# A graph and mixer network of two layers: the one-hot of each edge tile made by Pool ahead of its gather, in place of a zeroed tile

## The edit

In place of the zeroed tile and the wait for it, Pool makes the one-hot of the tile whose gather it is about to issue, and does not wait for it. TensorE waits for a count of tiles in place of a count of groups. VectorE makes only the shift matrices. Layer 0 had one operation for the six one-hots of a group and has six now, on Pool; layer 1 had one for each tile already. The six gathers of group 0 in layer 0 are issued bare (`alone=True`), and their one-hots are made at the start of the next stage.

```diff
--- before.py
+++ after.py
@@ -288,7 +288,7 @@
             for r, n in enumerate(HEAD_SPANS):
                 pool.memset(widths[:, r:r + 1], float(n)).then_inc(made, 1)
             pool.wait_ge(stored, NG * 16)
-            edge_sums.gather(pool, 0)
+            edge_sums.gather(pool, 0, alone=True)
 
         @block.vector
         def _(dve):
@@ -615,9 +615,7 @@
         self.onehot = m.sb("onehot", [P, self.ring * GE * W]) if onehot is None else onehot
         self.shift = m.sb("shift", [P, self.ring * P])
         self.span = m.sb("span", [P, 2 * width])
-        self.rest = m.sb("rest", [P, P])
         self.partial = m.ps("partial", [P, 512])
-        self.paused = m.sem("paused")
         self.gathered, self.featured = ([m.sem(f"{n}{k}") for k in range(ring)] for n in ("gathered", "featured"))
         self.counting, self.marked, self.shifted, self.used, self.moved, self.stored = (
             m.sem(n) for n in ("counting", "marked", "shifted", "used", "moved", "stored"))
@@ -643,17 +641,25 @@
     def held(self, g):
         return self.span[:, (g % 2) * self.width:(g % 2 + 1) * self.width]
 
-    def gather(self, pool, g):
+    def gather(self, pool, g, alone=False):
         if g >= self.ring:
             pool.wait_ge(self.used, g - self.ring + 1)
         to, w = self.slot(self.message, g, self.width), self.width
-        for n, k in enumerate(self.tiles(g)):
+        for k in self.tiles(g):
             t = self.place(g) + k
-            pool.memset(self.rest[:, :], 0.0).then_inc(self.paused, 1)
-            pool.wait_ge(self.paused, self.place(g) - HEAD + n + 1)
+            if not alone:
+                self.mark_tile(pool, g, k)
             pool.indirect_dma_start(out=to[:, k * w:k * w + D], out_offset=None, in_=self.table,
                                     in_offset=bass.IndirectOffsetOnAxis(ap=self.edges.src[:, t:t + 1], axis=0))\
                 .then_inc(self.gathered[g % self.ring], 16)
+
+    def mark_tile(self, pool, g, k):
+        e, t, hot = self.edges, self.place(g) + k, self.slot(self.onehot, g, W)[:, k * W:(k + 1) * W]
+        if self.weighted:
+            ins = pool.tensor_scalar(hot, e.node[:, 0:W], e.rel[:, t:t + 1], e.weight[:, t:t + 1], ALU.is_equal, ALU.mult)
+        else:
+            ins = pool.tensor_scalar(hot, e.node[:, 0:W], e.rel[:, t:t + 1], None, ALU.is_equal)
+        ins.then_inc(self.marked, 1)
 
     def features(self, sp, g):
         if g >= self.ring:
@@ -680,24 +686,14 @@
     def mark(self, dve, g):
         if g >= self.ring:
             dve.wait_ge(self.used, g - self.ring + 1)
-        e, hot = self.edges, self.slot(self.onehot, g, W)
-        if self.weighted:
-            for k in self.tiles(g):
-                t = self.place(g) + k
-                ins = dve.tensor_scalar(hot[:, k * W:(k + 1) * W], e.node[:, 0:W], e.rel[:, t:t + 1], e.weight[:, t:t + 1],
-                                        ALU.is_equal, ALU.mult)
-            ins.then_inc(self.marked, 1)
-        else:
-            dve.tensor_tensor(hot.rearrange("p (k n) -> p k n", n=W), e.node[:, 0:W].unsqueeze(1).to_broadcast([P, GE, W]),
-                              e.rel[:, self.place(g):self.place(g) + GE].unsqueeze(2).to_broadcast([P, GE, W]), ALU.is_equal)\
-                .then_inc(self.marked, 1)
+        e = self.edges
         if g:
             dve.tensor_scalar(self.slot_shift(g), e.apart[:, :], e.step[:, g:g + 1], None,
                               ALU.is_equal).then_inc(self.shifted, 1)
 
     def products(self, pe, g):
-        pe.wait_ge(self.marked, g + 1)
         tiles = self.tiles(g)
+        pe.wait_ge(self.marked, g * GE + len(tiles))
         pe.wait_ge(self.gathered[g % self.ring], (g // self.ring * GE + len(tiles)) * 16)
         if self.edge_rows is not None:
             pe.wait_ge(self.featured[g % self.ring], (g // self.ring + 1) * 16)
@@ -944,6 +940,8 @@
         @block.gpsimd
         def _(pool):
             head.number(pool)
+            for k in edge_sums.tiles(0):
+                edge_sums.mark_tile(pool, 0, k)
             for g in range(groups[0] + 1, groups[-1] + AHEAD + 1):
                 edge_sums.gather(pool, g)
```

## What the kernel has to compute

```python
def _L0_gnn_ref(feat, edge_feat, weight, bias, src, dst):
    out_deg = segment_sum(ones, src)
    feat_n = feat * maximum(out_deg, 1.0)[:, None] ** -0.5
    agg_h = segment_sum(feat_n[src], dst)
    agg_e = segment_sum(edge_feat, dst)
    rst = concatenate([agg_h, agg_e], 1) @ weight
    ...

xn = _layernorm(x)
x = x + _L0_gnn_ref(xn, edge_attr_64, ..., src, dst) + _L0_mix_ref(xn[None], ...)[0]
x = x + _L0_ffn_ref(_layernorm(x)[None], ...)[0]
xn = _layernorm(x)
x = x + _L1_gnn_ref(xn, src, dst, edge_weight, ...) + _L1_mix_ref(xn[None], ...)[0]
x = x + _L1_ffn_ref(_layernorm(x)[None], ...)[0]
```

## Where the time went without the edit

| | us |
|---|---|
| median of 3 runs | 2233.9 |
| lowest to highest | 2229.12 to 2237.0 |
| time of the profiled execution | 2238.09 |
| its span | 2236.0 |
| products of the groups, layer 0 | 97.4 to 570 |
| products of the groups, layer 1 | 1276.5 to 1757 |

### Profiler output for the unedited kernel

The page is one execution under the profiler, slowest core; times in us unless marked ns, Lnnn a source line. Parts: engine busy times, 40 slices in busy tenths (PEclk is TensorE's granted clock), DMA queues, the critical chain, the costliest instruction groups (busy, mean ns, idle before and its releaser), DMA issues. The chain is left out here.

```text
span 2236.0 us, 35585 instructions
## 1 busy us (share of the span) xinstructions
PE 1813.0 (81%) x10583; PEld 1416.9 (63%) x10584; DVE 1252.3 (56%) x3264; ACT 710.3 (32%) x1624; POOL 1063.8 (48%) x1571
## 2 busy tenths in 40 slices
PE   7499688677385999999965998769988766799976
PEld 5266465444263999999962566536666653688865
DVE  6664787876375444444458658634443385334446
ACT  4222434333441111112127931123222131233324
POOL 0687887787120222222220648888888100454442
PEclk9999898889696999999986999969999987899998
DMA  7555554444453011010123324343334408212224
GB/s 231 147 147 137 140 133 130 124 127 131 155 199 122 27 36 33 31 37 30 35 58 122 104 79 132 105 111 109 114 114 116 122 23 337 85 64 64 65 71 139
DMA packets 171242, 239.50 MB, mean 107 GB/s; under 512 B 74146, under 2 KB 139262, under 8 KB 168693
## 3 DMA queue, kind: packets, MB, share of 16 engines
q0 software_dynamic: 42336, 112.74, 17.9%
q1 hardware_dynamic: 116884, 113.45, 15.6%
q10 hardware_dynamic: 11904, 11.96, 1.7%
HBM read 184.86 MB, written 56.12 MB: 108 GB/s over the span
## 5 line engine op out<-in xcount | busy, mean ns | idle before, releaser
L654 POOL DMA_INDIRECT agg_message<-table,edges_src x638 | 635.5, 996 | 177.7 <-POOL agg_rest L652 172.1
L2821 PEld LDWEIGHTS ex_p_h<-ex_xT,ex_own_up 128*128 128x128 f32 (+1 forms) x2464 | 281.2, 192 | 2.7 <-issue 1.3
L2821 PE MATMUL ex_p_h<-ex_xT,ex_own_up 128*128 128x128 f32 (+1 forms) x2464 | 281.9, 276 | 1.0 <-DVE ex_xT L2872 1.0
L652 POOL MEMSET agg_rest<- 128x128 f32 x638 | 143.5, 225 | 170.8 <-DMA table<-layer_XN 75.0
L2780 POOL DMA_INDIRECT ex_x<-moe_in,route_token_at x58 | 57.4, 990 | 311.7 <-PE ex_p_x L2811 242.2
L2876 DVE COPY ex_own_up<-moe_up 128x1280 f32 x114 | 100.5, 883 | 168.6 <-PE ex_p_h L2821 167.8
L713 PE MATMUL agg_partial<-agg_message,moe_up 128*64 128x321 f32 x638 | 119.9, 517 | 77.1 <-issue 56.3
L2946 POOL DMA_INDIRECT ex_x<-moe_in,route_token_at x66 | 64.5, 978 | 172.7 <-PE ex_p_x L2977 93.0
L2864 ACT ACTIVATE ex_gate_h<-ex_p_h 128x640 f32<-128x640 f32 x56 | 39.5, 706 | 315.2 <-PE ex_p_h L2821 315.2
L3017 ACT COPY ex_own_up<-moe_up 128x1024 f32 x66 | 69.0, 1047 | 209.4 <-PE ex_p_h L2990 168.9
L725 ACT COPY agg_span<-agg_partial 128x321 f32<-128x321 f32 (+1 forms) x108 | 43.2, 400 | 272.8 <-PE agg_partial L717 253.3
(11 more groups left out here) (666 smaller groups left out, 3749.0 us busy)
## 6 DMA issues: line engine op xcount, KB each, us to landing
moe_up<-in_f_w SPq DMA_DIRECT2D x8, 1386.0 KB, 20.2
agg_message<-in_edge_rows SPq DMA_DIRECT2D x54, 192.0 KB, 3.9
agg_message<-table,edges_src POOLq DMA_INDIRECT x638, 2.8
sums<-agg_span SPq DMA_DIRECT2D x107, 80.2 KB
moe_up<-in_f_w SPq DMA_DIRECT2D x4, 2048.0 KB, 13.6
moe_down<-in_f_w SPq DMA_DIRECT2D x4, 2048.0 KB, 31.1
sums<-agg_span SPq DMA_DIRECT2D x107, 64.0 KB
moe0b_down<-in_f_w SPq DMA_DIRECT2D x8, 768.0 KB, 9.5
```

The lines of the kernel that those rows point to most:

```text
L652: pool.memset(self.rest[:, :], 0.0).then_inc(self.paused, 1)
L654: pool.indirect_dma_start(out=to[:, k * w:k * w + D], out_offset=None, in_=self.table, in_offset=bass.IndirectOffsetOnAxis(ap=self.edges.s ...
L2821: return pe.matmul(to, own_up[:, o:o + n], xT[:, k * D + c * P:k * D + (c + 1) * P], start=(c == 0), stop=(c == 1))
```

## A guess before measuring

Pool's round of gathers was taken to pace both graph stretches. Shortening it by 0.19 us frees 61 us a layer, of which 30 and 15 us arrive: 2233.9 - 45 = 2189 us, range 2135 to 2238 us.

## Measured

New time over old: 1.086, so slower.

The changed kernel takes 2428.0 us (median of 8 runs, 2425.8 to 2429.1) against 2235.1 us for the kernel before beside it: ratio 1.086, 95% interval 1.085 to 1.0874. It is slower by 193 us.

What follows compares the result with a forecast made beforehand.

Steps and rivals of the forecast that it cites:

- That Pool sets the pace: Both graph stretches: Pool's round, about 1.49 us a tile over 638 tiles, paces them; Pool hardly ever waits for a buffer.
- Two terms of the forecast round: Pool's round per tile: one-hot 0.30 us plus gather 0.996 us makes 1.30 us, 0.19 us less, 61 us a layer.
- The price of the one-hot: Pool's 128x64 one-hot, estimated at 0.30 us from a 304 ns select and VectorE's 315 ns; no row had this form.
- That memset and wait would give back 0.49 us: Pool's round: without the 225 ns memset and about 270 ns wait, only the 996 ns gather and the one-hot remain.
- How much of a shorter round would reach the time: Of 61 us in each layer, 30 us arrive in layer 0 and 15 us in layer 1, where TensorE is nearly full.
- The strongest way to the other side: Pool's one-hot takes 0.65 us or more beside busy VectorE; round grows 0.16 us, about 2270 us; slower had chance 0.16.
- That VectorE's relief would help: VectorE loses its one-hots, in layer 1 319 x 0.315 = 100 us, partly on its chain.

## Afterwards

### Why the prediction was wrong

The prediction gave 2189 us, a gain of 45 us, with a round of Pool 0.19 us shorter in both layers. Measured was a loss of 193 us.

**Main cause.** Pool's round, one step for each of 638 edge tiles, sets the length of both graph stretches, and the change made it longer instead of shorter: 1.45 to 1.71 us in layer 0 and 1.45 to 1.84 us in layer 1 (medians of gather to gather). The stretches grew by 72 and 121 us, together the 193 us of the result. A kernel in which Pool made the same one-hots into a tile that nothing reads, with VectorE and TensorE left as they were, took 2441.4 us against 2234.6 us. So it is the time on Pool that costs, not the hand-over.

**That Pool sets the pace: right.** With memset and wait taken out and nothing put in, the kernel fell from 2234.6 to 2162.7 us. Pool hardly waited for TensorE before (14.8 us in the whole of both stretches), and in the changed kernel no wait of its gathers or one-hots is put down to TensorE.

**Two terms of the forecast round failed,** what the one-hot costs and what memset and wait give back. The forecast change of the round was -0.19 us and the measured one +0.26 and +0.39 us. Of this miss the give-back makes about 0.29 us in both layers, and the price of the one-hot 0.17 us in layer 0 and 0.30 us in layer 1.

**The price of the one-hot, put at 0.30 us: wrong.** It took 0.47 us with one column operand and 0.60 us with two (medians), 0.50 and 0.667 us on average. The estimate came from a 128x128 select of 304 ns on Pool and from VectorE's 315 ns for the one-hot of layer 1. Neither is a measure of it. With VectorE idle a Pool comparison of 64 columns took 369 ns with a constant, 440 ns with a column operand and 576 ns with two operations and two column operands, and 599 ns for 128 columns with one: twice the time of the select of the same size.

**That memset and wait would give back 0.49 us: wrong too.** The prediction took the round without them for the gather's length, 0.996 us on average. Bare gathers of 0.95 us (median) do not follow each other at 0.95 us but at 1.25, since 0.30 us pass between them. Memset and wait together are as long as 0.49 us, but some 0.29 us of that lay in a gap that is there without them. The pause cost 0.20 us a round. The one-hot cost its full length on top of 1.25: 1.25 + 0.47 = 1.72 (1.71 measured), 1.25 + 0.60 = 1.85 (1.84 measured). With a one-hot ahead of it the gap is 0.17 us, but the gather is longer by 0.08 us and 0.03 to 0.04 us stand before the next one-hot, which makes up for it. Either error was enough by itself to lose the gain. An estimate of 0.30 us put on the right base gives 1.55 us, slower than 1.45. The right price in the prediction's own sum gives 0.47 + 0.996 = 1.47 us in layer 0, next to no change from its 1.49 us, and 1.60 us in layer 1, slower.

**How much of a shorter round would reach the time** was put at 30 of 61 us in layer 0 and 15 of 61 us in layer 1. The change could not test this, as the round grew. With memset and wait alone taken out, 0.20 us a round or 64 us a layer, the stretches shortened by 38 and 39 us, so layer 1 was put too low. Of a longer round nearly all arrives: 83 and 124 us of rounds became 72 and 121 us of stretch.

**The strongest way to the other side** was named with its mechanism, a one-hot of 0.65 us or more; it was near in layer 1 and too high in layer 0. Its fixed part for each column operand stood on no row; measured later, one such operand in place of a constant cost 71 ns. Its time of 2270 us was far too low for two reasons. It counted a growth of 0.16 us a round, on the same wrong base, where 0.26 and 0.39 us came. And 0.16 us over 638 rounds is 102 us, of which it let 36 us reach the time without a reason.

**That VectorE's relief would help: small.** VectorE's busy time over the span fell by 89 us. The kernel with unused one-hots on Pool, in which VectorE kept all its own, was 13 us slower than the changed kernel. Most of that was again time on Pool: its one-hots were 13 us longer in all, by their averages, with VectorE's own one-hots beside them. In these stretches VectorE was 52 to 68% busy before, and of TensorE's idle time ahead of the groups' products only 8.5 us were put down to VectorE's one-hots.

**The collisions between Pool and VectorE** are a minor part. Over the two stretches of the changed kernel one-hots more than 0.15 us above their median came 47 times, 26 us in excess in all, most of that time beside a VectorE operation on wide SBUF tiles (1.94 us beside a 128x1280 sum, against 0.60). In the kernel before, such delays of memsets and gathers came to 25 us and in the changed one, gathers included, to 45 us: 20 of the 193 us.

### What to carry to other kernels

Before work is moved to an engine, ask whether that engine ever waits for its consumer; if it hardly does, what is put into its loop is paid nearly as often as the loop runs (here 193 us of 207), and what the freed engine gains can be small (here 13 us). Read what a step costs from the distance of the same step with and without it (here six bare gathers at the start of a stage, or one run without the pause), not from its duration and the wait behind it, because a wait can lie in a gap that is there anyway. A price for an operation on another engine has to come from that operation on that engine, with its kind of operands.

### What the runs showed of the hardware that was not expected

Two indirect gathers of 128 rows in a row, with nothing between them in Pool's program, stand 1.25 us apart though each is 0.95 us long; this is the start of layer 0 in the changed kernel:

```profile
70.56 0.95 POOL L652 DMA_INDIRECT agg_message<-table,edges_src  x1 [0.30 <-issue]
71.81 0.95 POOL L652 DMA_INDIRECT agg_message<-table,edges_src  x1 [0.30 <-issue]
```

A memset of 0.22 us and a wait for its semaphore fit into that for 0.20 us more. A comparison of 0.47 us adds its full length: the gap ahead of the gather shrinks to 0.17 us, but the gather behind it takes 1.03 us in place of 0.95, and 0.04 us stand ahead of the next comparison. What the 0.30 us are, and why the gather behind a comparison is longer, was not tried. Pool's `tensor_scalar` took 440 ns for 64 columns and 599 ns for 128 with one column operand, 2.5 ns a column, and 369 ns for 64 columns with a constant, of which an estimated 210 ns don't depend on the width; a memset of the same 64 columns takes 151 ns.
